# Feed-forward attention: score and maxima matmuls of two heads on two row halves

### Which function is being tuned?

```python
def _gqa(x, ...):                       # 16 heads of 8, 4 key/value heads, 1024 positions
    scores = jnp.einsum('bhqd,bhkd->bhqk', q, k) / np.sqrt(HEAD_DIM)
    attn = jax.nn.softmax(scores, axis=-1)
    out = jnp.einsum('bhqk,bhkd->bhqd', attn, v)
...
def _moe(x, gate_w, w1, w2):            # 8 experts, two of them for each token
    h = gelu(einsum('ecd,edf->ecf', padded_x, w1)); out = einsum('ecf,efd->ecd', h, w2)
```

### Which lines change?

The 48 product rows and the 2 rows of maxima lie twice, at partitions 0 to 49 and at 64 to 113, with an even head on the first half and an odd head on the second. Score and maxima matmuls are issued in pairs, one on each half, into two banks, and each pair waits once for both banks. The maxima among the experts' matmuls stay one by one, but each reads one half only. Keys are kept once instead of in two versions. A step has two slots for maxima instead of four, and the value matmuls come last in it. The pause between the pieces is 4 steps instead of 12, and the loads of operands are twice as many of half the size for queries; their order among the loads of the maxima changes.

```diff
-SHIFT = 64
+PRODUCTS, TILE = 48, 64
...
-        q_op = fsb("q_op", [P, F_HEADS, T], BF16)
-        k_op = fsb("k_op", [P, 2, F_KV, T], BF16)
+        q_op = fsb("q_op", [P, F_HEADS // 2, T], BF16)
+        k_op = fsb("k_op", [P, F_KV, T], BF16)
...
-        f_fills = [(k_op[0:SHIFT, :, :, :], 0.0), (k_op[SHIFT:, 0, :, :], 0.0), (k_op[SHIFT:, 1, :, :], 1.0),
+        f_fills = [(k_op[TILE - 32:TILE, :, :], 1.0), (k_op[2 * TILE - 32:, :, :], 1.0),
...
-        REST = 12
+        REST = 4
...
-        SLOT_LOADS = 6 + 3 * 2
+        SLOT_LOADS = 2 * (6 + 3)
...
-                    sp.dma_start(q_op[row:row + F_DIM, REP * u:REP * (u + 1), :],
-                                 q_dram[qp, REP * F_DIM * u:REP * F_DIM * (u + 1)].rearrange("(h d) n -> d h n", d=F_DIM)
-                                 ).then_inc(ld[u], 16)
+                    src_ = q_dram[qp, REP * F_DIM * u:REP * F_DIM * (u + 1)].rearrange("(p r d) n -> r d p n", r=2, d=F_DIM)
+                    for r in range(2):
+                        rows = slice(TILE * r + row, TILE * r + row + F_DIM)
+                        sp.dma_start(q_op[rows, 2 * u:2 * u + 2, :], src_[r]).then_inc(ld[u], 16)
                     row += F_DIM
-                rows = slice(row - F_DIM * (3 - kp), row)
                 part = k_dram[kp, F_DIM * u:F_DIM * (u + 1), :]
                 src_ = part[None, :, :].to_broadcast([3 - kp, F_DIM, T])
-                for ver in range(2):
-                    sp.dma_start(k_op[rows, ver, u, :], src_).then_inc(ld[u], 16)
+                for r in range(2):
+                    rows = slice(TILE * r + row - F_DIM * (3 - kp), TILE * r + row)
+                    sp.dma_start(k_op[rows, u, :], src_).then_inc(ld[u], 16)
...
-        MAXIMA_AT, BESIDE_AT = (SCORE_BANKS, MAX_BANKS), (6, 2)
-
-        def maxima_tensor(pe, u, k, n, at=MAXIMA_AT):
-            first, number = at
-            i = k * NM + n
-            h, qt, half = n // (2 * NT), n // 2 % NT, n % 2
-            if at == MAXIMA_AT and i >= number or n >= number:
-                pe.wait_ge(F["mxd"], i - number + 1)
+        MAX_AT = SCORE_BANKS
+        def maxima_tensor(pe, u, k, n):
+            p, qt, half = n // (2 * NT), n // 2 % NT, n % 2
+            if k or 2 * n + 1 >= MAX_BANKS:
+                pe.wait_ge(F["mxd"], k * NM + 2 * n + 2 - MAX_BANKS)
             if n == 0 and k:
                 pe.wait_ge(F["lo2"], k)
-            pe.matmul(PS[:, first + n % number, :], q_op[:, REP * u + h, qt * P:(qt + 1) * P],
-                      k_op[:, 0, u, half * HALF:(half + 1) * HALF], start=True, stop=True).then_inc(F["mx"], 1)
-
-        def shift_tensor(pe, k, at=MAXIMA_AT):
+            for r in range(2):
+                rows = slice(TILE * r, TILE * r + PRODUCTS)
+                pe.matmul(PS[:, MAX_AT + (2 * n + r) % MAX_BANKS, :], q_op[rows, 2 * u + p, qt * P:(qt + 1) * P],
+                          k_op[rows, u, half * HALF:(half + 1) * HALF], start=True, stop=True).then_inc(F["mx"], 1)
+        BESIDE_AT, BESIDE_BANKS = 6, 2
+        def beside_tensor(pe, n):
+            r, m = n % 2, n // 2
+            p, qt, half = m // (2 * NT), m // 2 % NT, m % 2
+            rows = slice(TILE * r, TILE * r + PRODUCTS)
+            if n >= BESIDE_BANKS:
+                pe.wait_ge(F["mxd"], (F_KV - 1) * NM + n + 1 - BESIDE_BANKS)
+            pe.matmul(PS[:, BESIDE_AT + n % BESIDE_BANKS, :], q_op[rows, p, qt * P:(qt + 1) * P],
+                      k_op[rows, 0, half * HALF:(half + 1) * HALF], start=True, stop=True).then_inc(F["mx"], 1)
...
+        def maxima_vector(dve, k, n):
+            p, qt, half = n // (2 * NT), n // 2 % NT, n % 2
+            for r in range(2):
+                col = ((2 * r + p) * NT + qt) * 2 + half
+                dve.wait_ge(F["mx"], k * NM + 2 * n + r + 1)
+                if n == 0 and k:
+                    dve.wait_ge(F["m"], k)
+                dve.tensor_reduce(mpart[:, col:col + 1], PS[:, MAX_AT + (2 * n + r) % MAX_BANKS, :], AX,
+                                  ALU.max).then_inc(F["mxd"], 1)
...
-                sp.dma_start(q_op[SHIFT + i:SHIFT + i + 1, REP * u:REP * (u + 1), :].rearrange(
-                    "o h (j n) -> o (h j) n", n=P), sh[:, u, i, :]).then_inc(F["shl"], 16)
+                for r in range(2):
+                    row = TILE * r + PRODUCTS + i
+                    sp.dma_start(q_op[row:row + 1, 2 * u:2 * u + 2, :].rearrange("o p (j n) -> o (p j) n", n=P),
+                                 sh[2 * NT * r:2 * NT * (r + 1), u, i, :]).then_inc(F["shl"], 16)
+        SHIFT_LOADS = 4
...
-            plan, done, ahead = [], 0, NM * 4 // AHEAD
-            for quarter in range(4 * NS):
+            plan, done, ahead = [], 0, 2 * (2 * NP * 4 // AHEAD // 2)
+            for slot in range(2 * NS):
                 now = []
-                if done and done % NM == 0 and plan[-1] and plan[-1][-1] == (done // NM - 1, NM - 1):
-                    now.append((done // NM - 1, None))
-                due = quarter * AHEAD // 4 if quarter <= ahead else NM + int((quarter - ahead) * PACE / 4)
-                while done < min(due, NM * units) and (NM - 1) not in [n for _, n in now]:
-                    now.append(divmod(done, NM))
+                if done and done % NP == 0 and plan[-1] and plan[-1][-1] == (done // NP - 1, NP - 1):
+                    now.append((done // NP - 1, None))
+                due = slot * AHEAD // 4 + 1 if slot < ahead // 2 else NP + 1 + (slot - ahead // 2) * PACE // 4
+                while done < min(due, NP * units) and (NP - 1) not in [n for _, n in now]:
+                    now.append(divmod(done, NP))
                     done += 1
...
-            def scores(g, heads):
+            def scores(g, p):
                 u, st = divmod(g, STEPS)
                 qh, kt = st // NT, st % NT
-                for h in heads:
-                    i = g * REP + h
-                    if i >= SCORE_BANKS:
-                        pe.wait_ge(F["p"], i - SCORE_BANKS + 1)
-                    pe.matmul(PS[:, i % SCORE_BANKS, :], k_op[:, 1, u, kt * P:(kt + 1) * P],
-                              q_op[:, REP * u + h, qh * HALF:(qh + 1) * HALF], start=True, stop=True).then_inc(F["sc"], 1)
+                i = g * REP + 2 * p
+                if i + 1 >= SCORE_BANKS:
+                    pe.wait_ge(F["p"], i + 2 - SCORE_BANKS)
+                for r in range(2):
+                    rows = slice(TILE * r, TILE * r + PRODUCTS + 2)
+                    pe.matmul(PS[:, (i + r) % SCORE_BANKS, :], k_op[rows, u, kt * P:(kt + 1) * P],
+                              q_op[rows, 2 * u + p, qh * HALF:(qh + 1) * HALF], start=True, stop=True).then_inc(F["sc"], 1)
...
+            def maxima(slot):
+                for k, n in plan[slot]:
+                    if n is None:
+                        shift_tensor(pe, k)
+                    else:
+                        if (k, n) == (F_KV - 1, 0):
+                            pe.wait_ge(ld[0], 16 * SLOT_LOADS)
+                        maxima_tensor(pe, (k + 1) % F_KV, k, n)
             for g in range(NS):
                 u, st = divmod(g, STEPS)
                 if st == 0 and u:
-                    pe.wait_ge(F["shl"], 32 * u)
-                for part in range(4):
-                    if part < 2:
-                        scores(g, range(2 * part, 2 * part + 2))
-                    elif part == 2 and g:
-                        values(g - 1)
-                    for k, n in plan[4 * g + part]:
-                        if n is None:
-                            shift_tensor(pe, k)
-                        else:
-                            if (k, n) == (F_KV - 1, 0):
-                                pe.wait_ge(ld[0], 16 * SLOT_LOADS)
-                            maxima_tensor(pe, (k + 1) % F_KV, k, n)
-                    if part == 1 and g < len(beside) and beside[g]:
-                        piece_tensor(pe, beside[g], tail, more)
+                    pe.wait_ge(F["shl"], 16 * SHIFT_LOADS * u)
+                scores(g, 0)
+                maxima(2 * g)
+                if g < len(beside) and beside[g]:
+                    piece_tensor(pe, beside[g], tail, more)
+                scores(g, 1)
+                maxima(2 * g + 1)
+                if g:
+                    values(g - 1)
             values(NS - 1)
...
         def attention_sync(sp, tail, more):
+            def operands(u):
+                sp.wait_ge(F["sc"], REP * STEPS * (u + 1))
+                operands_sync(sp, u)
             shift_sync(sp, 1, 0)
+            if not more:
+                shift_sync(sp, 2, 1)
+                shift_sync(sp, 3, 2)
+                return
+            if not tail:
+                parts_sync(sp)
+                operands(0)
             shift_sync(sp, 2, 1)
             if tail:
-                shift_sync(sp, 3, 2)
-            if more:
                 parts_sync(sp)
-                for u in range(2):
-                    sp.wait_ge(F["sc"], REP * STEPS * (u + 1))
```

(108 more changed lines are left out.)

2 lines of the change are left out of this document (removed).

### Where does the old version spend its time?

One profiled execution on the slowest core, in us unless ns is written; L12 is line 12 of the kernel. 1 busy time (PEld: TensorE's weight loads), 2 busy tenths in 40 slices (PEclk: granted clock), 3 DMA queues, 4 the chain that ended last, 5 costly groups with the idle time before them and its releaser, 6 DMA issues.

```text
span 4158.0 us, 59306 instructions
## 1 busy us (share of the span) xinstructions
PE 3549.6 (85%) x20114; PEld 1968.6 (47%) x20306; DVE 2958.4 (71%) x8467; ACT 1959.2 (47%) x3734; POOL 730.8 (18%) x544
## 2 busy tenths in 40 slices
PE   5676675698998998987999999999698998999997
PEld 4565664122235234245677767777122225234245
DVE  5978978786848758724786867776786848858813
ACT  3333322276674665653333333333266673664652
POOL 3222222000000000000554545454100000000000
PEclk8777777699999999998999999999699999999998
DMA  2011010100010010000000000000200010010000
GB/s 59 1 31 23 8 31 27 33 22 13 1 33 2 1 33 1 1 1 32 1 1 1 1 1 1 1 1 3 58 21 13 1 33 2 1 33 1 1 1 21
DMA packets 63023, 57.56 MB, mean 14 GB/s; under 512 B 12480, under 2 KB 46592, under 8 KB 62720
## 3 DMA queue, kind: packets, MB, share of 16 engines
q1 hardware_dynamic: 62720, 53.77, 5.1%
HBM read 41.03 MB, written 12.19 MB: 13 GB/s over the span
## 4 chain that ended last, share of the span: by engine, by line
PE 67%; DVE 18%; DMA 4%; ACT 4%; issue 3%; SPq 2%; PEld 1%; PEldq 0%; another core or an unknown queue 0%; DVEq 0%; ACTq 0%; POOL 0%; POOLq 0%
PE ps L1205 11%; PE ps L1195 9%; PE ps L1137 9%; PE ps L1573 5%; PE ps L1308 5%; PE ps L1327 5%; PE ps L1601 5%; DVE mpart L1149 4%; DVE work L651 4%; DVE best L648 3%; PE ps L1587 2%; PE ps L1484 2%; DMA k_op<-k_dram 2%; ACT probs L1278 2%; PE ps L560 2%
## 5 line engine op out<-in xcount | busy, mean ns | idle before, releaser
L1149 DVE TENSOR_REDUCE mpart<-ps 128x1 f32<-128x512 f32 x2048 | 1282.8, 684 | 316.7 <-PE ps L1137 255.0
L1278 ACT ACTIVATE probs<-ps 128x512 f32<-128x512 f32 x2048 | 1059.8, 602 | 448.1 <-PE ps L1195 433.4
L1195 PE MATMUL ps<-q_op,k_op 128*128 128x512 bf16 x1980 | 653.8, 387 | 125.8 <-ACT probs L1278 51.8
L1137 PE MATMUL ps<-k_op,q_op 128*128 128x512 bf16 x1924 | 697.6, 401 | 73.4 <-DMA k_op<-k_dram 37.5
L1205 PE MATMUL ps<-probs,v_aug 128*32 128x512 f32 x4096 | 551.1, 610 | 2.3 <-ACT probs L1278 0.4
L1137 PEld LDWEIGHTS ps<-k_op,q_op 128*128 128x128 bf16 x2048 | 170.1, 98 | 626.9 <-DVE mpart L1149 437.5
L1195 PEld LDWEIGHTS ps<-q_op,k_op 128*128 128x128 bf16 x2048 | 191.8, 98 | 579.9 <-ACT probs L1278 364.5
L1629 ACT ACTIVATE c_p<-ps,c_shift 128x128 f32<-128x128 f32 (+7 forms) x256 | 190.4, 744 | 529.2 <-DVE c_shift L1673 529.2
L1719 POOL TENSOR_TENSOR c_p<-c_p,c_rec 128x128 f32<-128x128 f32 (+7 forms) x256 | 293.6, 1148 | 265.4 <-DVE c_rec L1680 264.7
L1371 DVE SCALAR_TENSOR_TENSOR src<-ps,wt,src 128x128 f32<-128x128 f32 x512 | 144.1, 344 | 260.3 <-PE ps L1327 260.3
L1601 PEld LDWEIGHTS ps<-c_pT,c_v 128*128 128x128 f32 x2304 | 286.4, 192 | 56.9 <-issue 49.0
(11 more groups left out here) (230 smaller groups left out, 4743.8 us busy)
## 6 DMA issues: line engine op xcount, KB each, us to landing
q_op<-q_dram SPq DMA_DIRECT2D x192, 64.0 KB
v_win<-v_dram SPq DMA_DIRECT2D x32, 320.0 KB, 7.3
q_dram<-q_part SPq DMA_DIRECT2D x24, 256.0 KB, 2.2
k_op<-k_dram SPq DMA_DIRECT2D x64, 48.0 KB
v_dram<-v_tok SPq DMA_DIRECT2D x4, 512.0 KB, 3.4
f_w<-in_L_ffn_w SPq DMA_DIRECT2D x2, 1024.0 KB
k_op<-k_dram SPq DMA_DIRECT2D x64, 32.0 KB
out<-x SPq DMA_DIRECT2D x1, 2048.0 KB, 8.7
```

The lines of the kernel that those rows point to most:

```text
L1137: pe.matmul(PS[:, first + n % number, :], q_op[:, REP * u + h, qt * P:(qt + 1) * P], k_op[:, 0, u, half * HALF:(half + 1) * HALF], start=T ...
L1149: dve.tensor_reduce(mpart[:, n:n + 1], PS[:, first + n % number, :], AX, ALU.max).then_inc(F["mxd"], 1)
L1195: pe.matmul(PS[:, i % SCORE_BANKS, :], k_op[:, 1, u, kt * P:(kt + 1) * P], q_op[:, REP * u + h, qh * HALF:(qh + 1) * HALF], start=True, st ...
L1278: act.activation(probs[:, g % 2, h, :], PS[:, i % SCORE_BANKS, :], ACT.Exp, scale=scale).then_inc(F["p"], 1)
```

### What were the times without the change?

| | before |
|---|---|
| measured time, median of 3 | 4165.0 us |
| span of the profiled execution | 4158.0 us |
| PE (TensorE matmul) busy | 3549.6 us, 85% |
| DVE (VectorE) busy | 2958.4 us, 71% |
| ACT (ScalarE) busy | 1959.2 us, 47% |
| chain that ended last | PE 67%, DVE 18%, DMA 4%, ACT 4% |
| DMA issues q_op<-q_dram | x192, 64.0 KB each |
| DMA issues k_op<-k_dram | x64 of 48.0 KB, x64 of 32.0 KB |

### What was expected?

TensorE was taken to set the attention step, with reductions bounding it after the change. From 4165 us, less 170 for VectorE's waits and 15 in steps without maxima, plus 8 for loads: about 3988 us, range 3890 to 4090 us.

### Did it help?

The kernel now needs 3.1% more time.

The changed kernel took 4286.24 us (median of 4 runs, 4266.63 to 4326.52) against 4166.38 us before (4164.21 to 4173.03): a ratio of 1.0307, 95% interval 1.0274 to 1.0340. The forecast was 3988 us, faster. The profiled execution is the longest one, with a span of 4324.5 us, so its parts add up to more than the median's loss.

The account below looks back on a forecast made before the run.

Parts of the forecast that it names:

- What bounds the attention, and that two halves run at once: In attention TensorE sets the step; two heads' matmuls stream at once, cutting its part from about 2.9 to 2.1 us.
- That the clock stays: In attention, work was priced from a stretch at the full clock; no term was given for a change of clock.
- The gain of the pairs: In attention, 170 us from VectorE's waits for maxima matmuls and 15 us in the steps without maxima.
- VectorE's waits for maxima matmuls: VectorE waits 255.0 us in all for maxima matmuls; two thirds taken as gained, 170 us.
- The other term: In steps without maxima, where ScalarE idles 0.33 us between groups of four: 15 us gained.
- The longer loads: Longer row of loads ahead of each block's first maxima: 4 us lost a block, 8 us in all.
- The strongest way to the other side: Halves do not overlap, serialised by second weight load or in-order queue: some 4215 us; chance of slower 0.09.

Follow-up runs that it names:

- the padded kernel: The changed kernel with each half contracting all its 64 rows, zeros in the added ones, instead of 48 or 50: 4164.65 us, 1.0013 of the kernel before.

### Why was the prediction wrong?

**What bounds the attention, and that two halves run at once: right.** TensorE set the step (busy 27.50 of 30 us before), and the pairs overlap: a maxima matmul of a pair fills 0.23 us of TensorE. At the full clock a step with four maxima went from 3.05 us to 2.71 us.

**That the clock stays: the step that failed, and the main cause.** The forecast took the full clock of the stretch it read as given and priced everything at it.
**The gain of the pairs, forecast as 185 us: right in kind, too large.** With the clock restored, the attention gained 71.3 us (1680.1 to 1608.8). The term that was mis-sized is VectorE's waits for maxima matmuls, of which two thirds of 255.0 us, 170 us, were to go. In the attention stages VectorE's idle time ahead of the reductions fell from 258.8 to 169.5 us in the padded kernel, by 89.3 us, and in an experts' stage with maxima it rose from 7.0 to 14.0 us. The forecast rested on a stretch with five reductions every 4.00 us; further on, four came every 3.05 us with 0.56 us of idle time, and the pairs leave 0.23 us of it. Part of the wait that was held by TensorE's work became a wait for two free banks: TensorE stands 0.47 us in a step for ScalarE, then makes a pair of scores, a pair of maxima and about 1.06 us of values in a row. The other term, 15 us in the steps without maxima, came to nothing: ScalarE's idle time fell there from 0.33 to 0.23 us, but its four exponents took 2.16 instead of 2.06 us, and a step stayed at 2.40 us. Taking about as much work out of the kernel before without pairs (its maxima matmuls on 128 of 512 columns) gained 121.6 us in the attention. That the difference of 50 us is the pair waits' is an inference, since that kernel also keeps the old order.

**The longer loads, forecast as 8 us of loss: another cause.** In the first head, where one unit's maxima are made alone, TensorE waited 18.2 us for keys, and 18.9 us before. What grew there is the reductions' time: 64 of them take 44.40 instead of 38.36 us. The clock is 1.2 GHz in both kernels. Single matmuls followed each other every 0.6 us, while a pair waits 0.79 us for VectorE, until two of the three banks are free, and comes every 1.39 us.

**What the forecast did not have: the experts' stages.** The change leaves their maxima single, but on half of the rows among matmuls on 128. Each such stage took 75.7 instead of 65.4 us at the full clock, 41.2 us over the four. With these matmuls alone put back on 128 rows (zero-padded keys) all four took 65.4 us, and in the kernel before with single matmuls on 66 rows they took 65.6 to 65.7 us; with 64 rows of one half they stayed at 75.7. What costs is the place on one half, not the smaller number of rows. The Trainium skill, "TensorEngine Tiling (Array Packing)", Key Properties, states that a change of the tiling mode drains TensorE; the trace agrees, with a 128-row matmul starting 0.32 us after a 48-row one instead of 0.22 us, and the weights starting with their own matmul and no longer ahead of it.

**The strongest way to the other side** was named as halves that do not overlap, for 4215 us. The time did end on that side, at 4286.2 us, but by another way: the halves overlap, and TensorE gives the time back in its clock. Of the 166.5 us between the profiled executions (that of the changed kernel is its longest, 4326.5 us, against a median of 4286.2), the pairs at the restored clock are -71.3, the clock +180.2, the experts' stages +41.2, and the rest +16.4.

### What carries over to other kernels?

Before cutting a matmul's rows or packing two on row halves, count the rows that still take part, and read the granted clock of the stage after the change. Zero rows that look like waste can hold the clock: here padding each half to 64 rows was worth 180 us of attention in the profiled executions, and 122 us of the kernel's median (4286.2 to 4164.7 us). Look at the gaps in TensorE's work as well, since most falls began there. Single matmuls on one half of the rows among full ones cost 10.3 us for 64 of them here, about 0.16 us each, so keep a stage in one shape.

### What did the runs show of the hardware that was not expected?

- Zero rows count for the clock. Cutting only zeros (128 to 66 rows) took the kernel from 4161.3 us to 4629.1 us or more. After one gap its clock stayed at 0.50 for 270 us, with TensorE busy for 267.38 of them; the kernel before had the full clock back within 10 us of each fall in its first attention stage.
- Added matmuls can make a kernel faster: repeating one pair of maxima a step on 48 rows a half, with two such pairs in the steps without maxima, took the changed kernel from 4286.2 to 4248.1 us, its attention stages at a clock of 0.91 to 0.97.
- Half of the rows is not the same as few rows: 64 single matmuls among 128-row ones cost 10.3 us a stage on 48 or 64 rows of one half, and 0.2 us on rows 0 to 65.
- The loss of clock is unsteady: the changed kernel scatters over 60 us (4266.6 to 4326.5) and the one on 66 rows over 143 us, where the kernel before stays within 9 us beside the first. Steps without maxima of the changed kernel ran in one batch at 1.00 and in the next at 0.50, with the same instructions:

```profile
1210.00:1240.00 30.00, 20.89 (x148) 4.28 (x146) 0.00 (x0) 27.22 (x52) 0.00 (x0) 1.00 0.05 14
...
1510.00:1540.00 30.00, 24.32 (x98) 3.28 (x96) 0.00 (x0) 18.04 (x34) 0.00 (x0) 0.50 0.08 26
```

At half the clock TensorE's busy share is the larger one (24.32 against 20.89 of 30 us), for fewer matmuls (98 against 148): in this stretch the higher busy share did not bring the clock back.
